# Attention and a mixture of experts: values of two pairs of blocks joined, three probability buffers, a packed value operand

## The edit

- `values` handles one head group, both halves of the keys, in one go: eight products behind one another in slots 2, 4 and 6, and for the last group in slot 0 of the next step. `pv_done` counts four times a block and no longer eight times.
- `pt` has three buffers and no longer two, and ScalarE waits for the group that read its buffer.
- `vt` is packed with 9 columns a head (8 values and a one) and no longer 32; each product still takes 32 columns, those behind the ninth from the heads next to it, and their results are not used.
- ScalarE's copies of the results move: half 0 from slot 4 to slot 5, half 1 from the end of the step to slot 1 of the next.
- The comparison of the chosen experts reads the unsigned indices, and the cast to `idxf` is gone.
- The ones that fill the last rows of `kbd` come from `rows`, which GpSimd fills, and `tril` lies elsewhere.

```diff
+PSLOTS = 3
+VR = HD + 1
+VW = H * VR + 32 - VR + 1
...
-        pt = sb("pt", [P, 2, HJ, N])
-        vt = sb("vt", [P, 2, NC, H, 32])
+        pt = sb("pt", [P, PSLOTS, HJ, N])
+        vt = sb("vt", [P, 2, NC, VW])
...
-            sp.wait_ge(fill_done, 3)
+            sp.wait_ge(fill_done, 4)
             sp.wait_ge(zero_done, 2)
-            ones = vt[0:2].rearrange("p s c h r -> p (s c h r)").rearrange("p (a n) -> p a n", n=N)
+            ones = rows[0:2].rearrange("p s k r -> p (s k r)")[:, 0:2 * HG * N].rearrange("p (a n) -> p a n", n=N)
...
+            pool.memset(rows[:], 1.0).then_inc(fill_done, 1)
             pool.memset(vt[:], 1.0).then_inc(fill_done, 1)
...
                     pair = PAIRS * b + p
-                    if pair >= 2:
-                        act.wait_ge(pv_done, pair - 1)
-                    act.activation(pt[:, pair % 2, 2 * hh:2 * hh + 2, :].rearrange("p j n -> p (j n)"), t_ps[hh][:, :],
+                    if pair >= PSLOTS:
+                        act.wait_ge(pv_done, (pair - PSLOTS) // NC + 1)
+                    act.activation(pt[:, pair % PSLOTS, 2 * hh:2 * hh + 2, :].rearrange("p j n -> p (j n)"), t_ps[hh][:, :],
                                    ACT.Exp, scale=SCALE).then_inc(exp_done, 1)

             def take_xo(b, half):
-                act.wait_ge(pv_done, PAIRS * b + 4 * (half + 1))
+                act.wait_ge(pv_done, HG * b + 2 * (half + 1))
...
+                    if p == 1 and live(t - 3):
+                        take_xo(t - 3, 1)
                     if p == 1 and live(t - 1):
                         nm_high(t - 1)
...
-                    if p == 4 and live(t - 2):
+                    if p == 5 and live(t - 2):
                         take_xo(t - 2, 0)
...
-                if live(t - 2):
-                    take_xo(t - 2, 1)
...
-            def values(b, p):
-                g, c = p // NC, p % NC
-                pe.wait_ge(exp_done, 16 * b + 2 * p + 2)
-                if p % 4 == 0 and b >= 1:
-                    pe.wait_ge(xo_taken, 2 * (b - 1) + p // 4 + 1)
-                if p == 0:
+            def values(b, g):
+                pe.wait_ge(exp_done, 16 * b + 4 * g + 4)
+                if g % 2 == 0 and b >= 1:
+                    pe.wait_ge(xo_taken, 2 * (b - 1) + g // 2 + 1)
+                if g == 0:
                     pe.wait_ge(vt_taken, b + 1)
-                for j in range(HJ):
-                    mm = pe.matmul(bank(o_ps, g)[32 * j:32 * j + 32, :], vt[:, b % 2, c, g * HJ + j, :],
-                                   pt[:, (PAIRS * b + p) % 2, j, :], start=(c == 0), stop=(c == NC - 1))
+                for c in range(NC):
+                    for j in range(HJ):
+                        at = (g * HJ + j) * VR
+                        mm = pe.matmul(bank(o_ps, g)[32 * j:32 * j + 32, :], vt[:, b % 2, c, at:at + 32],
+                                       pt[:, (PAIRS * b + NC * g + c) % PSLOTS, j, :], start=(c == 0), stop=(c == NC - 1))
                 mm.then_inc(pv_done, 1)
...
                         scores_t(t - 2, p)
-                        if p > 0:
-                            values(t - 2, p - 1)
+                        if p in (2, 4, 6):
+                            values(t - 2, p // 2 - 1)
+                    if p == 0 and live(t - 3):
+                        values(t - 3, HG - 1)
...
-                if live(t - 2):
-                    values(t - 2, PAIRS - 1)
...
-                    dve.tensor_copy(idxf[:], idx8[:, 0:TOPK]).then_inc(route_step, 1)
                     dve.reciprocal(wsum[:, 1:2], wsum[:, 0:1]).then_inc(route_step, 1)
...
-                    dve.tensor_tensor(onehot[:], idxf[:].unsqueeze(2).to_broadcast([P, TOPK, E]),
+                    dve.tensor_tensor(onehot[:], idx8[:, 0:TOPK].unsqueeze(2).to_broadcast([P, TOPK, E]),
                                       iota16.unsqueeze(1).to_broadcast([P, TOPK, E]), ALU.is_equal).then_inc(route_step, 1)
```

More of the change, by code:

```diff
@@ L106, in build @@
         idx8 = sb("idx8", [P, 8], U32)
-        idxf = sb("idxf", [P, TOPK])
         wsum = sb("wsum", [P, 2])
@@ L162, in build @@
             ("xtt", [P, 2, 2, 2 * P], F32R))
[L163 to L166, removed]
+        w2_hi, padrow = over(
+            values_at, route_at, ("w2_hi", [HH, 2, E, N], F32R), ("padrow", [P, ROW], F32))
+        tril, big, tab, h1, hu, hs, hst, ysb, xt = over(
+            route_at, end_at, ("tril", [P, E, E], F32), ("big", [P, E, E], F32), ("tab", [P, 10, E], F32),
             ("h1", [P, 2, HID], F32), ("hu", [P, 2, HID], F32), ("hs", [P, 2, HID], F32),
@@ L273, in build @@
         W_ALL = 16 * len(SMALL)
-        ROUTE = 10
+        ROUTE = 9
         STEPS = range(-3, B + 4)
@@ L373, in _ @@
             sp.wait_ge(t_ready, 16 * B)
-            sp.wait_ge(pv_done, PAIRS * B)
+            sp.wait_ge(pv_done, HG * B)
             sp.dma_start(w2_lo[:].rearrange("p c e n -> p (c e n)").bitcast(F32), w2.rearrange("p c e n -> p (c e n)")).then_inc(w2_loaded, 16)
@@ L944, in take_v @@
                 if b == 0:
-                    dve.wait_ge(fill_done, 3)
-                    dve.wait_ge(keyones, 16 * HJ * QSLOTS // 2)
+                    dve.wait_ge(fill_done, 4)
                 if b >= 2:
-                    dve.wait_ge(pv_done, PAIRS * (b - 1))
+                    dve.wait_ge(pv_done, HG * (b - 1))
                 for c in range(NC):
-                    ins = dve.tensor_tensor(vt[:, b % 2, c, :, 0:HD], m_ps[0][:, c * P:(c + 1) * P].rearrange("p (h d) -> p h d", d=HD),
+                    ins = dve.tensor_tensor(vt[:, b % 2, c, 0:H * VR].rearrange("p (h r) -> p h r", r=VR)[:, :, 0:HD], m_ps[0][:, c * P:(c + 1) * P].rearrange("p (h d) -> p h d", d=HD),
                                             bv_sb[:].rearrange("p (h d) -> p h d", d=HD), ALU.add)
@@ L1006, in route @@
                     dve.wait_ge(route_step, n + 6)
-                    dve.tensor_copy(idxf[:], idx8[:, 0:TOPK]).then_inc(route_step, 1)
                     dve.reciprocal(wsum[:, 1:2], wsum[:, 0:1]).then_inc(route_step, 1)
                 if part == 6:
-                    dve.wait_ge(route_step, n + 8)
-                    dve.tensor_tensor(onehot[:], idxf[:].unsqueeze(2).to_broadcast([P, TOPK, E]),
+                    dve.wait_ge(route_step, n + 7)
+                    dve.tensor_tensor(onehot[:], idx8[:, 0:TOPK].unsqueeze(2).to_broadcast([P, TOPK, E]),
                                       iota16.unsqueeze(1).to_broadcast([P, TOPK, E]), ALU.is_equal).then_inc(route_step, 1)
@@ L1016, in route @@
                 if part == 7:
-                    dve.wait_ge(route_step, n + 9)
+                    dve.wait_ge(route_step, n + 8)
                     if b >= 1:
@@ L1138, in _ @@
             one = tab[:, 9, 0:4]
-            dve.wait_ge(pv_done, PAIRS * B)
+            dve.wait_ge(pv_done, HG * B)
             dve.memset(padrow[:, 0:N + 1], 0.0)
```

## What the kernel has to compute

```python
def _L0_xattn_ref(query, key, value, encoding, Wq, bq, Wk, bk, Wv, bv, Wm, bm):
    B, D, N, H = (4, 128, 256, 16); HD = D // H
    q = proj(Wq, bq, query).reshape(b, HD, H, n)     # rotary embedding on q and k
    k = proj(Wk, bk, key).reshape(b, HD, H, n)
    v = proj(Wv, bv, value).reshape(b, HD, H, n)
    scores = einsum('bdhn,bdhm->bhnm', q, k) / sqrt(HD)
    prob = softmax(scores, axis=-1)
    x = einsum('bhnm,bdhm->bdhn', prob, v)
    return einsum('oi,bin->bon', Wm, x.reshape(b, d_model, n)) + bm[None, :, None]

def _L0_ffn_ref(x, gate_w, gate_b, w1_shared, w2_shared, w3_shared, w1_routed, w2_routed, w3_routed):
    scores = sigmoid(einsum('ed,btd->bte', gate_w, x)) + gate_b
    weights, indices = top_k(scores, 4)              # of 16 experts
    weights = weights / weights.sum(-1, keepdims=True)
    shared_out = silu(x @ w1_shared) * (x @ w3_shared) @ w2_shared
    ...                                              # the four experts' outputs, weighted
    return shared_out + routed_out

x = x + _L0_xattn_ref(_layernorm(x), ctx_2048, ctx_2048, ...)
return x + _L0_ffn_ref(_layernorm(x), ...)
```

## Baseline

| what | value |
|---|---|
| time, median of 3 runs | 692.83 us (691.5 to 695.36) |
| the profiled execution's span | 693.2 us |
| TensorE (PE) busy, of the span | 542.9 us, 78% |
| VectorE (DVE) busy | 466.1 us, 67% |
| ScalarE (ACT) busy | 327.6 us, 47% |
| GpSimd (POOL) busy | 290.8 us, 42% |
| from 216 to 238 us (22 us): PE, DVE, ACT busy | 21.32, 17.70, 13.47 us |
| from 348 to 395 us (47 us): PE, DVE, ACT busy | 45.69, 24.01, 31.53 us |

### Profiler output for the unedited kernel

The page is one execution under the profiler, slowest core; times in us unless marked ns, Lnnn a source line. Parts: engine busy times, 40 slices in busy tenths (PEclk is TensorE's granted clock), DMA queues, the critical chain, the costliest instruction groups (busy, mean ns, idle before and its releaser), DMA issues.

```text
span 693.2 us, 13833 instructions
## 1 busy us (share of the span) xinstructions
PE 542.9 (78%) x3698; PEld 402.0 (58%) x3698; DVE 466.1 (67%) x1215; ACT 327.6 (47%) x818; POOL 290.8 (42%) x309
## 2 busy tenths in 40 slices
PE   3168898989999999999999943059899998999200
PEld 2034565656666666666666521049899898899200
DVE  5057566767787787787765356976666665666498
ACT  1101566656566566666557675035455454455000
POOL 6533323436564455654223444914444443444200
PEclk9555799999999999999999975569999999999755
DMA  5144344445444454544421072623433333333495
GB/s 137 52 128 137 99 125 116 111 119 148 126 132 126 134 140 121 146 112 123 124 79 36 32 169 66 145 62 97 122 106 108 110 109 108 100 101 88 155 274 177
DMA packets 59073, 81.45 MB, mean 117 GB/s; under 512 B 7886, under 2 KB 50773, under 8 KB 58926
## 3 DMA queue, kind: packets, MB, share of 16 engines
q1 hardware_dynamic: 48646, 60.67, 31.1%
q0 software_dynamic: 6912, 16.86, 8.7%
q10 hardware_dynamic: 3456, 3.16, 1.6%
HBM read 46.36 MB, written 36.26 MB: 119 GB/s over the span
## 4 chain that ended last, share of the span: by engine, by line
DMA 38%; SPq 21%; PE 20%; DVE 12%; issue 6%; POOL 2%; ACT 1%; DVEq 0%; POOLq 0%; ACTq 0%
DMA stage<-hl 22%; SPq L321 8%; SPq L333 7%; PE t_ps L862 6%; PE m_ps L884 4%; DVE yo L1224 4%; DMA xt<-xs 4%; DMA ys<-ysb,xt 4%; DMA mstage<-nmt 4%; DMA xs<-rows,slotu 3%; DVE tcol L1164 2%; PE s_ps L850 2%; PE o_ps L697 2%; PE t_ps L685 2%; PE o_ps L872 1%
## 5 line engine op out<-in xcount | busy, mean ns | idle before, releaser
L935 DVE TENSOR_REDUCE nm<-s_ps 128x2 f32<-128x512 f32 x256 | 171.1, 681 | 76.3 <-PE s_ps L674 74.7
L514 ACT ACTIVATE pt<-t_ps 128x512 f32<-128x512 f32 x256 | 139.3, 599 | 67.1 <-PE t_ps L685 66.0
L482 POOL DMA_INDIRECT ys<-ysb,xt x80 | 78.1, 977 | 117.8 <-DVE ysb L1201 110.1
L674 PE MATMUL s_ps<-kbd,qs 96*128 96x512 f32 x256 | 110.9, 509 | 19.6 <-DMA kbd<-stage 15.7
L685 PE MATMUL t_ps<-qs,kbd 104*128 104x256 f32 x512 | 90.6, 297 | 10.5 <-DMA qs<-mstage 5.9
L685 PEld LDWEIGHTS t_ps<-qs,kbd 104*128 104x128 f32 x512 | 78.7, 193 | 27.5 <-ACT pt L514 9.2
L697 PE MATMUL o_ps<-pt,vt 128*32 128x256 f32 x1024 | 82.7, 395 | 0.0
L862 PE MATMUL t_ps<-w_hi,xtt 128*128 x320 | 79.2, 329 | 1.7 <-DVE xtt L1181 1.7
L448 POOL DMA_INDIRECT xs<-rows,slotu x64 | 64.2, 1003 | 25.1 <-issue 17.5
L674 PEld LDWEIGHTS s_ps<-kbd,qs 96*128 96x128 f32 x256 | 47.9, 206 | 46.3 <-DVE nm L935 17.9
L884 PE MATMUL m_ps<-w_hi,hst 88*128 x320 | 71.3, 304 | 0.2 <-DVE hst L1194 0.2
(11 more groups left out here) (130 smaller groups left out, 987.5 us busy)
## 6 DMA issues: line engine op xcount, KB each, us to landing
stage<-hl SPq DMA_DIRECT2D x96, 128.0 KB
xt<-xs SPq DMA_DIRECT2D x80, 129.0 KB, 2.1
yg<-ys SPq DMA_DIRECT2D x16, 512.0 KB, 4.9
qs<-stage SPq DMA_DIRECT2D x16, 384.0 KB
kbd<-stage SPq DMA_DIRECT2D x64, 96.0 KB
w_lo<-w SPq DMA_DIRECT2D x16, 352.0 KB, 8.7
w_lo<-w SPq DMA_DIRECT2D x1, 2816.0 KB
x_all<-x SPq DMA_DIRECT2D x16, 128.0 KB, 2.1
```

Source lines behind the costliest of these rows:

```text
L482: pool.indirect_dma_start(ys, bass.IndirectOffsetOnAxis(ap=xt[:, i % TS, N + 1:N + 2].bitcast(U32), axis=0), ysb[:, i % TS, :], None, boun ...
L514: act.activation(pt[:, pair % 2, 2 * hh:2 * hh + 2, :].rearrange("p j n -> p (j n)"), t_ps[hh][:, :], ACT.Exp, scale=SCALE).then_inc(exp_d ...
L674: mm = pe.matmul(s_ps[hh][:, :], qs[0:QK, b % QSLOTS, g, c * P:(c + 1) * P], kbd[0:QK, b % QSLOTS, g, 2 * hh:2 * hh + 2, :].rearrange("p j ...
L935: dve.tensor_reduce(nm[:, b % 2, at:at + HG * NC + 1:HG * NC], s_ps[hh][:, :].rearrange("p (j n) -> p j n", j=2), AX.X, ALU.max, negate=Tr ...
```

## Forecast, written ahead of the run

SyncE's loop to DRAM and back was taken to bound the attention steps, TensorE only from 348.09 us. Savings of 2.4 us behind the loop and some 0.2 us for the cast gave 692.8 - 2.6 = 690.2 us, range 685 to 694.

## Timing with the edit

Run time went up by 0.93%.

| kernel | median | runs | ratio to the kernel before, 95% interval |
|---|---|---|---|
| before | 695.11 us (690.62 to 700.11) | 20 | 1 |
| changed | 701.50 us (697.15 to 706.58) | 20 | 1.0093, 1.0067 to 1.0119 |

The account below looks back on a forecast made before the run.

Parts of the forecast that it names:

- the loop paces the attention steps, and TensorE's savings become waiting: Attention steps until 348.09 us: SyncE's loop, round 21.5 us, sets the end; TensorE's savings there give nothing.
- the larger fill at the start: Start of the kernel: the larger fill is covered by other work, with no term in the sum.
- the steps behind the loop: Three more steps that do values behind 348 us, where TensorE is the chain: 2.4 us saved.
- 12 exits: Three steps behind 348 us: 12 idle times ahead of a weight load go, 0.2 us each, 2.4 us.
- The price of an exit: TensorE, values to next weight load: 0.2 us saved per joining, an estimate between nothing and the idle 0.41 us.
- four such savings a step become waiting for the loop, and give nothing: Steps that the loop paces: four savings of 0.2 us, 0.8 us a step, become waiting and give nothing.
- The term that the prediction put at nothing: Steps paced by SyncE's loop: TensorE's 0.8 us a step becomes waiting, so the whole gains nothing there.
- The rival that was named for slower: Slot 1: copying xo first (about 0.6 us) holds VectorE; TensorE lags 0.4 us in 16 steps, 699 us; slower 0.09.

## Afterwards

### Why the prediction was wrong

**The main cause.** The largest part of the 0.93% comes from the joined order as it was placed: the last group of a block was put into slot 0 of the next step, behind the wait for the maxima that come back from DRAM. At the addresses of the kernel before, the changed order takes 1.0056 of its time (1.0011 to 1.0100). With its buffers at multiples of 256 bytes, where the old order loses nothing (0.9997), it takes 1.0055 (1.0018 to 1.0091). With that one group moved ahead of the wait, at the addresses of the kernel before, it takes 0.9999 (0.9965 to 1.0034). So the placement costs some 0.56%, 4 us; an estimate from these three intervals is 0.1 to 1.0%. With every pair multiplied by itself again the kernel takes 0.9954 (0.9917 to 0.9992), which the intervals do not tell apart from the joined order with the group ahead of the wait.

The rest of the 0.93%, 0.37% by difference, is put down to the addresses, which moved when `vt` shrank, `pt` grew and the cast's buffer went. That addresses can cost time is shown by the old order with all buffers at a remainder of 224 of 256 bytes: 1.0121 (1.0063 to 1.0179). How much they cost at the changed kernel's own mixture of remainders is not: the old order there measured 1.0026 (0.9977 to 1.0075), with medians 0.68% apart. So the cost of the order is shown, and its share of the 0.93% is not known closely.

**Right: the loop paces the attention steps, and TensorE's savings become waiting.** The prediction said that SyncE's loop, which sends queries and keys to DRAM and fetches them back, sets the pace, and that joining values would only make TensorE wait for it. From 150 to 326 us TensorE is busy for 7.3 us less (172.40 to 165.10 us of 176), and in seven steps its weight loads wait 8.7 us for the maxima, where no such wait was listed before. The loop's own waits are all for transfers, and with half of the values left out its rounds were hardly shorter, 302.7 us and not 306.6 us from the first fetch to the last. That the larger fill at the start is covered holds too: the first fetch of `qs` stands at 33.07 us before and at 32.87 us after.

**Right in sign: the steps behind the loop.** Foreseen were 12 exits (the idle time from a group of values to the next weight load) of 0.2 us, 2.4 us. From the last fetch to the load of the second weights the kernel takes 57.0 us and not 58.9, 1.9 us less. But with every pair multiplied by itself again it takes 57.7 us. So most of it, 1.2 us, comes from the other parts of the change. The joined values are worth less there: four kernels that join them have 57.0 to 57.5 us, from one profile each. (The old order has 58.8 to 59.2 us in three kernels, and 57.7 us in a fourth, in an execution 5.9 us above its median.) The price of an exit was set at 0.2 us and measured 0.14 us (2 x 0.57 us less 1.00 us). Nor did the saving show in the whole: 0.9962 was predicted, and even with the last group ahead of the wait the kernel takes 0.9999.

**The step that failed: "four such savings a step become waiting for the loop, and give nothing".** It took a saving that is not used as a saving that costs nothing. The prediction priced the products and not where the last of them went. Ahead of the wait that group had been free, since TensorE had nothing else to do while the maxima were under way; behind it, 1.0 us of work a step follows a wait, of 0.86 us in one step. From the issue of the maxima's fetch to the projection behind it each step takes 3.56 to 3.60 us in the changed kernel, and 2.49 to 2.68 us with the group moved ahead. The term that the prediction put at nothing is the loop: from the first fetch to the last its rounds took 306.6 us before and 310.7 us after, 4.1 us more, and 303.7 us with the group moved ahead. These are single executions, 2.3, 3.2 and 4.8 us below their medians, so part of the last difference is the choice of execution. The prediction held the rounds to be fixed by transfers. They are made of transfers, but they did not stay at their length. Spare time on TensorE by itself does not lengthen them: with half of the values left out they took 302.7 us.

**Missed altogether: addresses.** The prediction has no term for them. The packed operand moved what lies behind it: `hl` and `nmt`, from which the loop writes to DRAM, moved by 1440 bytes; `kbd` and `qs`, into which it fetches, lie ahead of it and moved by 32 bytes, as the cast's buffer went.

**The rival that was named for slower was another one.** It was the copy of the results ahead of the maxima's copy in slot 1, holding up VectorE, to 699 us. With the copies moved and the values apart the kernel takes 0.9954, so the moved copies cost nothing that shows. That its 6.4 us (0.4 us in 16 steps) are also the size of the measured loss is chance.

**Open.** Why transfers take longer when TensorE's slot 0 is longer, although SyncE's queue waits for no engine, is not settled. Where they do is known: of the 4.1 us, 3.7 us lie between the first issue of the writes to `stage` and the fetch (196.6 and 200.3 us in 15 rounds). GpSimd's scatters share the transfer engines with the loop and depend on the engines' pace, but they start 0.8 to 1.1 us behind the issue of the maxima's fetch in most steps of the kernel before and after alike, so the traces do not show a shift that would explain it. Nor is it shown how much of the loss lies in the loop and how much in the routed experts' tiles, which took 189.6 us before and 191.3 us after in these profiles from their first product to their last, within what executions of one kernel differ by.

### What to carry to other kernels

When a loop of transfers paces an engine, ask of each piece of work on that engine on which side of the loop's wait it stands: here work ahead of the wait was free, and the same work moved behind it was not, though the total shrank. A change that resizes a buffer also moves all that lie behind it; put them back with an unused gap before a difference under one per cent is put down to the order of work. And a releaser in the chain is worth a look at its time: where the wait it ends took 0.02 us, nobody waited.

### What the runs showed of the hardware

A start address inside a group of 256 bytes can make the packets that GpSimd's queue reads from SBUF take longer. In the trace's packet records the median packet of 4096 bytes from `ysb` takes 159 ns where `ysb` stands at a remainder of 0, 174 to 180 ns at 128, and 181 to 185 ns at 224. The packets of 1024 bytes on SyncE's queue while `stage` is written from `hl` show no such step: their median is 46 ns at 0, at 128 and at 224. The first four rounds of the loop, in which no scatter runs yet, sum to 69.95 us with `hl` at 0 in the changed order; at 128 they take 70.4 to 72.3 us in five kernels, and at 224 71.7 to 73.4 us in three. These ranges touch, with one execution of each kernel, so a cost of the address in the loop is not shown.

The Trainium skill, "DMA: Bandwidth & Descriptors", section "How a descriptor splits into AXI transactions", says that a transaction must start at a multiple of 256 bytes and that the unused bytes ahead of an unaligned start are fetched and cost beats too. For a row of 1024 bytes it would make 32 beats at a remainder of 0, 36 at 128 and 39 at 224, an estimate from that page. The order of the packets from `ysb` here agrees with it; the 46 ns of the loop's packets of 1024 bytes do not, and the measurement decides. The whole time follows that order only at 224 (1.0121): at 0 the old order was no faster than at 128 (0.9997).
